# Out products copied by ScalarE and added to means, projections and state by accumulating transfers

## The edit

ScalarE copies each out product from PSUM to a buffer (outs). GpSimd then issues accumulating transfers: the state, as it was, to p and r in SBUF (recall); the chunk of outs to p and r; and the chunk to the state in DRAM. p is loaded straight into xy. VectorE's adds to the state and its sums of state with p and r are gone. The multiplication of y's modes by a factor (en) moves into the constants; the energy sum takes one multiplication in its place, and the first phase squares r mode by mode, with a scale each. The out products are taken up at steps 2 to 12, where they were at 2 to 19, and what follows them comes four steps earlier.

```diff
-BACK_STEP = [2, 3, 4, 6, 7, 8, 9, 10, 12, 13, 14, 15, 16, 17, 18, 19]
-CHUNK_STEP = [BACK_STEP[c * JC + JC - 1] + 1 for c in range(CHUNKS)]
+BACK_STEP = [2, 3, 3, 4, 5, 5, 6, 7, 7, 8, 9, 9, 10, 11, 11, 12]
+
+RECALL_STEP = [1, 2, 10, 13]
+STATE_STEP = [5, 8, 11, 14]
+CHUNK_STEP = [n + 2 for n in STATE_STEP]
 SUM_STEP = [n + 1 for n in CHUNK_STEP]
 GN_STEP = SUM_STEP[-1] + 1
-DT_STEP = [[XP_STEP + 1, 5, 20][m // MT] for m in range(KI)]
-Z_STEP = [n for n in (0, 1, 11, GN_STEP - 1, LN_STEP, LN_STEP + 2) for _ in range(2)]
+DT_STEP = [[XP_STEP + 1, 8, 21][m // MT] for m in range(KI)]
+Z_STEP = [n for n in (0, 5, 13, GN_STEP + 1, LN_STEP, LN_STEP + 10) for _ in range(2)]
...
+            def recall(t, h, c):
+
+                pool.wait_ge(pr_full[c % 2], ((t.s + 1) * (CHUNKS // 2) + c // 2 + 1) * 32)
+                pool.sem_inc(pool_steps, 1)
+                pool.dma_start(p_and_r(h, c), twice(s_d[h, c]), accum_op=ALU.add).then_inc(s_recalled[c % 2], 16)
+
+            def add_state(t, h, c):
+
+                uses = (t.s - 1) * (CHUNKS // 2) + c // 2 + 1
+                for j in range(c * JC, (c + 1) * JC):
+                    k, n = t.bank("out", j)
+                    pool.wait_ge(mm_free[k], FREE + n + 1)
+                if t.front is not None:
+                    pool.wait_ge(s_recalled[c % 2], uses * 16)
+                    pool.sem_inc(pool_steps, 1)
+                    pool.dma_start(p_and_r(h, c), twice(outs[:, c % 2, :]), accum_op=ALU.add).then_inc(pr_added[c % 2], 16)
+                pool.sem_inc(pool_steps, 1)
+                pool.dma_start(s_d[h, c], outs[:, c % 2, :], accum_op=ALU.add).then_inc(s_added[c % 2], 16)
...
+            def copy_out(t, n):
+
+                for j in on(n - 1, BACK_STEP):
+                    c, k, b = j // JC, t.bank("out", j)[0], t.s - 1
+                    if j % JC == 0 and c < 2:
+                        act.wait_ge(outs_free, FREE + b)
+                    if j % JC == 0 and c >= 2:
+                        act.wait_ge(s_added[c % 2], (b * (CHUNKS // 2) + c // 2) * 16)
+                        if t.front is not None:
+                            act.wait_ge(pr_added[c % 2], (b * (CHUNKS // 2) + c // 2) * 16)
+                    act.wait_ge(mm_done, t.made("out", j))
+                    act.activation(chunk4(outs[:, c % 2, :])[:, :, j % JC, :],
+                                   mm_ps[:, k, 0:TOK].rearrange("p (g n) -> p g n", g=HG), ACT.Copy).then_inc(mm_free[k], 1)
...
                 for n in range(STEPS):
                     if here and n + 1 < STEPS:
                         ahead(t.s, t.l, t.h, n + 1)
+                    if t.back is not None:
+                        copy_out(t, n)
...
-                for j in on(n - 1, BACK_STEP):
-                    c, k = j // JC, t.bank("out", j)[0]
-                    if j % JC == 0:
-                        dve.wait_ge(s_full[c % 2], ((s + 2) * (CHUNKS // 2) + c // 2 + 1) * 16)
-                    dve.wait_ge(mm_done, t.made("out", j))
-                    v = chunk4(lds[:, c % 2, :])[:, :, j % JC, :]
-                    dve.tensor_tensor(v, v, mm_ps[:, k, 0:TOK].rearrange("p (g n) -> p g n", g=HG), ALU.add
-                                      ).then_inc(mm_free[k], 1)
...
-                for c in on(n, CHUNK_STEP):
-                    k = c % 2
-                    dve.wait_ge(pr_full[k], (s * (CHUNKS // 2) + c // 2 + 1) * 32)
-                    dve.wait_ge(s_full[k], (s * (CHUNKS // 2) + c // 2 + 1) * 16)
-                    if t.back is not None:
-                        read_out(t, "out", c * JC + JC - 1)
-                    dve.tensor_tensor(xy[:, h, c * CHUNK:(c + 1) * CHUNK], ldp[k], lds[:, k, :], ALU.add).then_inc(p_sum, 1)
-                    dve.tensor_tensor(ldr[k], ldr[k], lds[:, k, :], ALU.add).then_inc(r_sum, 1)
...
-                if g == GROUPS - 1:
-                    dve.tensor_tensor(images(uv), images(uv), en, ALU.mult).then_inc(yhat_ready, 1)
-                else:
-                    o.done(dve.tensor_tensor(images(uv), images(uv), en, ALU.mult))
```

More of the change, by code:

```diff
@@ L73, in interpolation, with energy_scales @@
     return r
+def energy_scales():
+    con, _ = constants()
+    return [float(np.sqrt(con[0, C_EN + k])) for k in range(T)]
 def constants():
@@ L94, in constants @@
     con[:, C_ONE:C_ONE + P] = 1.0 / HID
[L95 to L99, removed]
+    en = 0.5 * e / n
+    con[:, C_RS:C_RS + T] = 1 / (e * en)
+    con[:, C_PS:C_PS + T] = e / (lam * n * (PIX // T)) / en
+    con[:, C_LE:C_LE + T] = lam / e * en
+    con[:, C_EN:C_EN + T] = en ** 2
+    con[:, C_IE:C_IE + T] = en / e
     rmat = np.kron(ry, rx).T
@@ L261, in to_points, with to_modes @@
     o.link(dve.tensor_tensor(dst(0), dst(0), src(1), ALU.add))
-def to_modes(dve, o, src, dst):
+def to_modes(dve, o, src, dst, ready=None):
     o.done(dve.tensor_tensor(dst(0), src(0), src(2), ALU.add))
@@ L269, in to_modes @@
     o.link(dve.scalar_tensor_tensor(dst(2), src(1), -2.0, dst(0), ALU.mult, ALU.add))
-    o.link(dve.tensor_tensor(dst(0), dst(0), src(1), ALU.add))
+    last = dve.tensor_tensor(dst(0), dst(0), src(1), ALU.add)
+    if ready:
+        last.then_inc(ready, 1)
+    else:
+        o.link(last)
 def along_x(buf, n):
@@ L394, in images @@
                                    ACT.Copy).then_inc(ysum_full, 1)
+            scales = energy_scales()
             def square(g):
                 act.wait_ge(staged, g + 1)
-                act.activation(sq_r[:], stage[:, 0].rearrange("p j b k -> p (j b k)"), ACT.Square).then_inc(r_squared, 1)
+                for k, scale in enumerate(scales):
+                    ins = act.activation(sq_r[:].rearrange("p (j b k) -> p j b k", b=QB, k=T)[:, :, :, k], stage[:, 0, :, :, k],
+                                         ACT.Square, scale=scale)
+                ins.then_inc(r_squared, 1)
             images(0, 0)
@@ L502, in layers @@
     dtw = sb("dtw", [RANK, INNER], F32)
-    xy = sb("xy", [P, 2, CHUNKS * CHUNK], F32)
-    ld = sb("ld", [P, 4 * CHUNK], F32)
-    lds = sb("lds", [P, 2, CHUNK], F32)
+    xr = sb("xr", [P, HALVES * CHUNKS + 2, CHUNK], F32)
+    tok = sb("tok", [P, KH * TOK], F32)
+    outs = sb("outs", [P, 2, CHUNK], F32)
     us = sb("us", [P, 2, KI * TOK], F32)
@@ L517, in layers @@
     rexp = sb("rexp", [P, TOK], F32)
[L518 to L521, removed]
+    RING = HALVES * CHUNKS
+    xy = xr[:, 0:RING, :].rearrange("p (h c) n -> p h (c n)", h=HALVES)
+    ldr = [xr[:, RING + k, :] for k in range(2)]
+    tok2 = xr[:, RING:RING + 2, :].rearrange("p k n -> p (k n)")[:, 0:KH * TOK]
     mm_ps = ps("mm_ps", [P, MB, 512], F32)
@@ L535, in layers @@
     pr_full = [sem(f"pr_full{i}") for i in range(2)]
-    s_full = [sem(f"s_full{i}") for i in range(2)]
-    s_stored = [sem(f"s_stored{i}") for i in range(2)]
+    s_recalled = [sem(f"s_recalled{i}") for i in range(2)]
+    pr_added = [sem(f"pr_added{i}") for i in range(2)]
+    s_added = [sem(f"s_added{i}") for i in range(2)]
+    outs_free = sem("outs_free")
     bc_stored = sem("bc_stored")
@@ L542, in layers @@
     mm_free = [sem(f"mm_free{i}") for i in range(MB)]
-    p_sum, r_sum, r_sq = sem("p_sum"), sem("r_sum"), sem("r_sq")
+    r_sq = sem("r_sq")
     ge_done = sem("ge_done")
@@ L562, in layers @@
     yhat_ready = sem("yhat_ready")
-    cgrp_sum = sem("cgrp_sum")
+    cgrp_sum, cgrp_read = sem("cgrp_sum"), sem("cgrp_read")
     sp_steps = sem("sp_steps")
@@ L573, in totals, with p_and_r, twice @@
         return odd[:] if m % 2 else xy[:, h, KI * TOK:KI * TOK + NS * TOK]
+    def p_and_r(h, c):
+        return xr[:, h * CHUNKS + c:RING + c % 2 + 1:RING + c % 2 - h * CHUNKS - c, :]
+    def twice(v):
+        return v.unsqueeze(1).broadcast_to([P, 2, CHUNK])
     def adds(s, n):
@@ L645, in finished, with load_pr @@
                 return mm_done, t.made(kind, i + (kind in ("in", "z")))
[L647 to L651, removed]
+            def load_pr(t, s, h, c):
+                if c < 2 and t.here is not None:
+                    after(h_ready, s * KH)
+                if c < 2 and t.back is not None:
+                    after(scanned, t.s * STEPS)
+                if c >= 2:
+                    after(ge_done, s * CHUNKS + c - 1)
+                if c >= 2 and t.back is not None:
+                    after(yhat_ready, FREE + t.s)
+                for a, buf in ((1, xy[:, h, c * CHUNK:(c + 1) * CHUNK]), (0, ldr[c % 2])):
                     sp.dma_start(buf.rearrange("p (g n) -> p g n", n=PACK),
@@ L654, in load_pr @@
                                  ).then_inc(pr_full[c % 2], 16)
[L656 to L665, removed]
             def load_vec(t, s, h):
@@ L672, in load_vec, with load_upto @@
                 sp.dma_start(vec[:, h, :], src).then_inc(vec_full, 16)
[L674 to L680, removed]
-                if t.back is not None:
[L683 to L701, removed]
+            def load_upto(t, s, h, step, done):
+                for c in range(2, CHUNKS):
```

(67 more changed lines are left out.)

## What the kernel has to compute

```python
v, x0 = gn(x), x                                               # 32 groups of 64 channels
xp = v.reshape(B, C, 3, H // 3, 3, W // 3).mean(axis=(3, 5))   # 9 tokens an image
tok = xp.reshape(B, C, 9).transpose(0, 2, 1) @ pe_w + pe_b     # 2048 -> 768
h = layernorm(tok) * ln_g + ln_b
xz = h @ in_w                                                  # 768 -> 2 x 1536
xs, z = (xz[..., :INNER], xz[..., INNER:])
xc = silu(depthwise_conv3(xs) + conv_b)
dbc = xc @ xproj_w
delta = softplus(dbc[..., :48] @ dtproj_w + dtproj_b)
s = exp(delta * A) * s + delta * Bp * xc                       # scan over the 9 tokens, 16 states
y = (sum over states of s * Cp + xc * D_param) * silu(z)
out = (y @ out_w).transpose(0, 2, 1).reshape(B, C, 3, 3)       # 1536 -> 2048
x = x0 + jax.image.resize(out, (B, C, H, W), method='bilinear')
```

## The kernel as it stood

| what | before |
|---|---|
| median of three runs | 4626.99 us |
| the profiled execution's own time | 4636.56 us |
| its span in the profile | 4634.9 us |
| TensorE (PE) busy | 3075.0 us, 66% |
| VectorE (DVE) busy | 3567.8 us, 77% |
| ScalarE (ACT) busy | 1507.0 us, 33% |
| GpSimd (POOL) busy | 1742.9 us, 38% |
| queue q0, which GpSimd feeds | 174.98 MB, 18.7% of the 16 DMA engines |

### Profiler output for the unedited kernel

How to read it: one execution, slowest core, us unless ns; L and a number is a source line. 1 busy time by engine, 2 the same in 40 slices (tenths; PEclk the granted TensorE clock), 3 DMA queues, 4 the chain that set the end, 5 groups by cost and what they waited for, 6 DMA issues and landing times. The chain is left out here.

```text
span 4634.9 us, 41476 instructions
## 1 busy us (share of the span) xinstructions
PE 3075.0 (66%) x12610; PEld 2216.0 (48%) x12610; DVE 3567.8 (77%) x3372; ACT 1507.0 (33%) x2663; POOL 1742.9 (38%) x1110
## 2 busy tenths in 40 slices
PE   7677773754768758768758759759768227655554
PEld 5555552533546546646536546536546115323232
DVE  6999998268888888888888888887887852656564
ACT  5444452143343343343343443443343310000000
POOL 0000000036565565566566565566565650000000
PEclk9888886876878978879879879879879668555555
DMA  7454543264577567577567568567557526999999
GB/s 292 199 234 183 249 174 138 98 183 104 141 195 191 151 181 208 129 192 217 137 179 218 140 177 224 129 177 205 151 148 206 119 63 241 422 423 423 423 423 399
DMA packets 249936, 982.84 MB, mean 212 GB/s; under 512 B 16320, under 2 KB 85440, under 8 KB 235408
## 3 DMA queue, kind: packets, MB, share of 16 engines
q1 hardware_dynamic: 172960, 654.67, 39.0%
q0 software_dynamic: 42992, 174.98, 18.7%
q10 hardware_dynamic: 33792, 151.00, 7.9%
HBM read 640.54 MB, written 184.32 MB: 178 GB/s over the span
## 5 line engine op out<-in xcount | busy, mean ns | idle before, releaser
L1207 DVE TENSOR_TENSOR_SCAN st<-dA,work_ps 128x1152 f32<-128x1152 f32 x384 | 980.7, 2554 | 224.2 <-DMA xy<-st 73.7
L829 PE MATMUL mm_ps<-us,wring 128*128 128x288 f32 x3072 | 773.7, 414 | 405.4 <-DVE zs L1232 203.7
L998 ACT ACTIVATE dA<-xy,neg_a 128x256 f32<-128x256 f32 x1536 | 651.5, 497 | 934.5 <-DVE st L1207 875.0
L829 PEld LDWEIGHTS mm_ps<-us,wring 128*128 128x128 f32 x3072 | 593.2, 194 | 582.2 <-DVE us L1217 160.2
L771 POOL TENSOR_TENSOR st<-st,bc 128x1152 f32<-128x1152 f32 x288 | 803.6, 2790 | 176.9 <-DVE st L1207 176.1
L829 PE MATMUL mm_ps<-hid,wring 128*128 128x288 f32 x2304 | 622.6, 433 | 131.6 <-DVE zs L1232 79.2
L371 PE MATMUL sums<-xb,st_con 128*128 128x288 f32 x2048 | 534.8, 426 | 204.8 <-DMA xb<-x_dram 204.8
L829 PEld LDWEIGHTS mm_ps<-hid,wring 128*128 128x128 f32 x2304 | 465.5, 204 | 288.3 <-issue 91.6
L371 PEld LDWEIGHTS sums<-xb,st_con 128*128 128x128 f32 x2048 | 409.8, 201 | 329.4 <-issue 211.1
L1402 DVE TENSOR_TENSOR xa<-xa,acc 128x1152 f32<-128x1152 f32 x256 | 336.6, 1351 | 270.3 <-DMA xa<-x_dram 256.5
L1191 DVE TENSOR_TENSOR work_ps<-bc,work_ps 128x1152 f32<-128x1152 f32 x384 | 521.5, 1358 | 8.7 <-DVE work_ps L1186 1.3
(11 more groups left out here) (159 smaller groups left out, 3798.7 us busy)
## 6 DMA issues: line engine op xcount, KB each, us to landing
xb<-x_dram SPq DMA_DIRECT2D x64, 2304.0 KB, 14.0
xa<-x_dram SPq DMA_DIRECT2D x64, 2304.0 KB, 49.1
out_dram<-xa ACTq DMA_DIRECT2D x64, 2304.0 KB, 33.3
wring<-outw_dram SPq DMA_DIRECT2D x128, 768.0 KB, 5.1
xy<-st POOLq DMA_DIRECT2D x144, 576.0 KB, 5.6
wring<-inp_dram SPq DMA_DIRECT2D x96, 768.0 KB, 4.7
odd<-st POOLq DMA_DIRECT2D x120, 576.0 KB, 5.2
wring<-pe_dram SPq DMA_DIRECT2D x48, 1024.0 KB, 5.3
```

The costliest lines, as they stand in the source:

```text
L829: ins = pe.matmul(mm_ps[:, k, 0:TOK], lhs(n), rhs(n), start=(n == 0), stop=(n == ksteps - 1))
L998: ins = act.activation(v, d, func, bias=bias, scale=neg_a[:, h, a:a + 1])
L1207: dve.tensor_tensor_scan(st[:, n % NST, :], dA[:, n % NDA, :], drive_ps, 0.0, ALU.mult, ALU.add).then_inc(scanned, 1)
```

## Timing with the edit

The kernel now needs 6.9% more time.

The change makes the kernel slower: 4947.55 us (median of four runs, 4946.49 to 4949.94) where it was 4624.34 us beside it; the ratio is 1.0689 (95% interval 1.0668 to 1.071). The range of the prediction, 4510 to 4860 us, does not hold it.

A forecast was written before the change was run, and what follows sets the result against it. VectorE bounds the kernel except where TensorE paces the out products. A slot (48 scan steps) goes from 356 us to 356 - 123 + 110 + 27 - 5 = 365, plus 3; seven slots of +12 give 4705 us, between 4510 and 4860.

The forecast's parts named there:

- What bounds the stage: Out-product stage: TensorE paces it, about 110 us; VectorE, held back through ScalarE, fills about 55 of those.
- The stage gets 13 us shorter: Out-product stage: its length goes from 123 us to 110 us, TensorE's time for the out, z and dt products.
- Steps moved behind the stage: Scan steps shared with out products cut from seventeen to ten; some six, 27 us, move behind, less 5 us.
- The transfers cost 3 us a slot: Accumulating transfers, 11.8 MB a slot, need 62 us of all sixteen engines; late weights and y sums add 3 us.
- The removed work: VectorE's chunk sums, PSUM adds and factor multiplies: 189 us in 7.2 slots, or 26 us a slot, come off.
- The other side, 4530 us: Earlier norm, token and input products fill waits behind the stage, half the removed work shows; chance of faster 0.29.
- a token sum: The 3 us a slot added for late weights and late y sums.

## Looking back

### Why the forecast of slower was right and its size was wrong

The change cost 6.9%, and it has two causes of like size, which add up. The bytes of the accumulating transfers cost 4.3%: with those transfers cut to 64 of 1152 columns, and every issue, packet and wait kept, the ratio to the kernel before fell from 1.0689 to 1.0257. The closer schedule of the out products costs 3.4%: with the old step lists put back alone it fell to 1.0353. With both taken away it was 0.9922, so all else in the change brings 0.8%: the removed VectorE work, the state loads and stores that SyncE no longer makes, and ScalarE's copies. The sum 4.3 + 3.4 - 0.8 is the 6.9% measured; in time, about 200, 156 and -36 us.

The forecast added up a slot: 13 us less for the stage of the out products, 22 us more for scan steps moved behind it, 3 us for the transfers, in all +12. Over the six slots of the trace that have both out products and a norm, the slot went from 358.4 to 408.9 us, +50. The transfers are 28 us of the difference, and the moved steps 11.

**What bounds the stage: right.** The prediction said that TensorE paces the sixteen out products, at 6.0 us each, and that ScalarE, which waits for each in order and also makes the scan's factors (dA), would hold VectorE to that pace, busy for 55 of 110 us. In the changed kernel with the bytes taken out, TensorE was busy for 116 of the stage's 121 us and VectorE for 60. In the changed kernel itself the scan waits 350.7 us for factors, where it waited 65 before. Copying is not what makes the tie: with the new step lists alone, and VectorE still adding the products, the kernel before took 5049.17 us, and VectorE's own wait for out products rose from 208 to 321 us (that run also waits 317 us for its state loads, so its size is its own).

**The stage gets 13 us shorter: right, as far as TensorE goes.** From the first take-up of a product to the last it took 119.1 us before and, with the bytes taken out, 105.5 us: 13.6 us less. In the changed kernel it took 124.3 us, and those 19 us more belong to the transfers.

**Steps moved behind the stage: right in kind, too small.** The forecast moved six steps, 27 us, and took off 5 us of removed work: 22 us a slot. Six it was: seventeen scans started between the first take-up and the last before, eleven after. But from the last take-up to the next slot's first it was 239.3 us before and 272.4 us with the bytes taken out, 33 us more. Eight of the 33 lie between the last product and the norm (14.4 us before, 22.5 us then), a stretch that now holds an add by transfer, and that the forecast left as it was. The forecast's own counts also disagree: ten steps in place of seventeen are seven fewer, and it reckons with six; with seven its slot would be 5 us longer. Five step lists were changed together, and how much of the 3.4% each of them carries stays open.

**The transfers cost 3 us a slot: wrong, and the largest error.** Their price on the DMA engines was right: 62 us of all sixteen were forecast, and queue q0 went from 27.8% of 355 us to 39.9% of 400 us, which is 61 us more. What failed was the step from there to the time. The prediction itself said that most of it would fall into a stage with DMA at 0.81, and then charged 3 us. The bytes cost about 200 us, 31 us in each of the six slots that move all 20 units (the forecast counted seven): 377.9 us a slot without them, 408.9 us with them. Of these 31 us, 30 lie between the first take-up and the norm (128.0 us without them, 157.7 us with them). In that stage the DMA share rose to 0.92 and two kinds of transfer got slower. The load of a product's weights went from 5.1 to 8.4 us, longer than the 6.0 us that TensorE needs for the product, and TensorE's matmuls stood 87.5 us for out weights in the whole program, against 41.8 us before and 13.7 us with the bytes gone. And a transfer for the y sums (over the scan's states) landed 11.2 or 9.2 us after its issue where it took 6.7 or 6.2 us, so that VectorE's waits for y sums doubled, from 123 to 247 us; with the bytes gone they were 102 us. No run took away one of the two and kept the other, so how the 200 us split between weights and y sums is open. The norm's own wait for the add is not the reason: with only that add at full size (8 of 20 units) the kernel took 4835.49 us, and with only the other transfers (12 of 20) 4880.68 us, where a cost by bytes alone gave 4834 and 4872.

The Trainium skill says, in "DMA: Bandwidth & Descriptors", section "Queues, rings and completion order", that each DMA engine takes turns between the queues that have work for it, a packet at a time. The trace agrees in so far as the queues slow each other: weights go by SyncE's queue and the adds by GpSimd's, the bytes on SyncE's queue did not grow (43.44 MB in a slot before, 38.62 after), and still their loads got slower. The single turns are not to be seen in it. For the y sums no second queue is needed: they ride on GpSimd's queue, as the adds do.

**The removed work: it was there, and it hardly counted.** VectorE's busy time fell by 217 us in the changed kernel. With bytes and schedule both taken away the time fell by 0.8% only, and none of that in the six slots: a slot took 358.3 us there and 358.4 us before. Two things in the trace of that run stand against the removed work. VectorE's busy time was only 94 us lower there, as other operations took longer: the 96 multiplications that prepare the scans took 1703 ns each where they took 767 (983 in the changed kernel). And the scan ran into the next limits: its waits for y sums were 280 us there and 123 before, and those for factors 117 and 65. That these two swallowed the gain is read from the trace; no run took them away, and why the operations took longer isn't shown.

**The other side, 4530 us:** it supposed that earlier norm and token products would fill waits behind the stage. They didn't: VectorE's wait for token products rose from 28 to 102 us in the stretch that holds nine tenths of the scans.

### What to carry to other kernels

Work that is moved from a busy engine to DMA has to be charged in the stretch in which it runs. Here the DMA share already stood at 0.81, and the engine that paces the stretch waited for loads about as long as its own work; there the added transfers cost about half of their time on all engines (31 of 61 us a slot), with either schedule. That is one kernel's figure, but it is a better first guess than a token sum.

When steps of the bottleneck engine are taken out of a stretch that another engine paces, they are not saved but moved behind it: here six steps fewer made the stretch 14 us shorter and the rest of the slot 33 us longer. The engine that takes up the products in order is tied to the pace of the one that makes them, and so is whatever waits for its other work.

### What had not been expected of the hardware

The cost went closely by bytes, whichever transfer moved them and whether its result was needed soon. With the add of the products to p and r alone at full size (8 units of 0.59 MB a slot) it was 78 us over the kernel with all of these transfers cut (4757.67 us), with the other transfers alone (12 units) 123 us, and with all 20 units about 197 us (from the ratio 1.0689 on 4635.67 us); each is uncertain by 20 to 30 us. The packets were as many in all of them, 60656 on GpSimd's queue. The cost didn't show in one wait alone: 12 units left VectorE's waits for y sums at 237 us, near those with all 20, 247 us, and 8 units left them at 124 us.

The length of VectorE's operations isn't fixed either: the same 96 multiplications of 128 x 288 took 767 ns each in the kernel before, 983 in the changed kernel and 1703 with the old step lists and the transfers cut. No run shows what sets it.
